# Ranking tokens in three column blocks, with expert 0's work spread over the counts

### What is the reference?

```python
capacity = ceil(T / E * 1.25)                     # 2048 / 8 * 1.25 = 320
probs = softmax(tokens @ router_w.T)
top1_idx, top1_prob = argmax(probs), max(probs)
order = lexsort((-top1_prob, top1_idx))           # within an expert: the likeliest first
pos_in_group = arange(T) - start[sorted_e]        # a token's rank within its expert
keep = pos_in_group < capacity
final_e = where(keep, top1_idx, 0)                # dropped tokens go to expert 0
for e in range(8):
    y = relu(tokens @ W1[e] + b1[e]) @ W2[e] + b2[e]
    out += where(final_e == e, y, 0)
```

### What was edited?

The columns are ranked in three blocks, of 8, 4 and 4 tiles, so there are 48 units of `compare` and `counts` in place of 32, over the same number of columns in all. `places` runs three times and has six instructions in place of nine; what doesn't depend on the rank (`kept`, the base of `slot`) is computed once ahead of the loop's places. GpSimd waits for the slots ahead of tiles 0, 8 and 12. Expert 0 has 13 units inside the loop in place of 6, evenly spread; the add of its first output chunk, `y0(0)`, follows compare 37 instead of the last one. Core of the diff:

```diff
+COLUMNS = [(0, 8), (8, 12), (12, 16)]
+COUNT_BANK = (2, 3, 1)
+RANKED = [(n, t) for n in range(len(COLUMNS)) for t in range(NT)]
...
-                    if t % TPB == 0:
-                        pool.wait_ge(S["slot"], t // TPB + 1)
+                    for n, (first, _) in enumerate(COLUMNS):
+                        if t == first:
+                            pool.wait_ge(S["slot"], n + 1)
...
-                    n, t = u // NT, u % NT
-                    first = TPB * n
-                    own = min(max(t - first, 0), TPB) * P
-                    rest_at = own + (P if t // TPB == n else 0)
+                    n, t = RANKED[u]
+                    first, last = COLUMNS[n]
+                    wide = P * (last - first)
+                    own = min(max(t - first, 0), last - first) * P
+                    rest_at = own + (P if first <= t < last else 0)
...
+                step(V.tensor_scalar(kept[:], best[:], float(E) - 0.5, None, ALU.is_lt))
+                step(V.tensor_scalar(slot[:], best[:], -float(CAP), float((E - 1) * CAP), ALU.mult, ALU.add))
+                V.tensor_tensor(slot[:], slot[:], trash[:], ALU.subtract)
...
-                    V.tensor_scalar(nz[:, h], rnk[:, h], float(CAP), None, ALU.is_lt)
-                    step(V.tensor_scalar(top[:, h], best[:, h], float(E) - 0.5, None, ALU.is_lt))
-                    step(V.tensor_tensor(nz[:, h], nz[:, h], top[:, h], ALU.mult))
-                    step(V.scalar_tensor_tensor(slot[:, h], best[:, h], -float(CAP), rnk[:, h], ALU.mult, ALU.add))
-                    step(V.scalar_tensor_tensor(slot[:, h], slot[:, h], float((E - 1) * CAP), trash[:, h], ALU.add, ALU.subtract))
+                    V.scalar_tensor_tensor(nz[:, h], rnk[:, h], float(CAP), kept[:, h], ALU.is_lt, ALU.mult)
+                    step(V.tensor_tensor(slot[:, h], slot[:, h], rnk[:, h], ALU.add))
                     step(V.tensor_tensor(slot[:, h], slot[:, h], nz[:, h], ALU.mult))
                     V.tensor_tensor(slot_i[:, h], slot[:, h], trash[:, h], ALU.add).then_inc(S["slot"], 1)
...
-                for u in range(NB * NT):
+                for u in range(len(RANKED)):
                     compare(u)
                     if u == NT + 2:
                         places(0)
-                    if u == 31:
+                    if u == 2 * NT + 2:
+                        places(1)
+                    if u == 2 * NT + 5:
                         y0(0)
-                places(1)
+                places(2)
...
-                for u in range(NB * NT):
+                for u in range(len(RANKED)):
                     counts(u)
-                    if u % 8 == 1 or u >= NT and u % 4 == 1:
+                    if done - 2 < 13 * (u + 1) // len(RANKED):
                         expert0(done)
                         done += 1
```

More of the change, by code:

```diff
@@ L132, in build @@
         top, esum, prob, best, rnk, nz, slot = (sb(f"r_{n}", [P, NT]) for n in ("top", "esum", "prob", "best", "rnk", "nz", "slot"))
+        kept = sb("r_kept", [P, NT])
         at_zero = sb("r_at_zero", [P, NT])
@@ L738, in compare @@
                     if u >= 4:
                         dve.wait_ge(S["count"], u - 3)
-                    mine, their = before[:, u % 4], prow[:, T * n:T * (n + 1)]
+                    mine, their = before[:, u % 4, 0:wide], prow[:, P * first:P * last]
                     if own > 0:
                         ins = V.tensor_scalar(mine[:, 0:own], their[:, 0:own], prob[:, t:t + 1], None, ALU.is_lt)
-                    if rest_at < T:
+                    if rest_at < wide:
                         ins = V.tensor_scalar(mine[:, rest_at:], their[:, rest_at:], prob[:, t:t + 1], None, ALU.is_le)
-                    if t // TPB == n:
+                    if first <= t < last:
@@ L746, in compare @@
                         ins = V.scalar_tensor_tensor(mine[:, own:rest_at], their[:, own:rest_at], prob[:, t:t + 1], earlier[:], ALU.subtract, ALU.is_lt)
                     ins.then_inc(S["before"], 1)
+                step(V.tensor_scalar(kept[:], best[:], float(E) - 0.5, None, ALU.is_lt))
+                step(V.tensor_scalar(slot[:], best[:], -float(CAP), float((E - 1) * CAP), ALU.mult, ALU.add))
+                V.tensor_tensor(slot[:], slot[:], trash[:], ALU.subtract)
                 def places(n):
-                    h = slice(TPB * n, TPB * (n + 1))
+                    first, last = COLUMNS[n]
+                    h = slice(first, last)
@@ L752, in places @@
                     dve.wait_ge(S["count"], NT * (n + 1))
-                    step(V.tensor_tensor(ex[:, h], bank[2 + n][:, 0:TPB * E].rearrange("p (t e) -> p t e", e=E), oh[:, h], ALU.mult))
+                    got = bank[COUNT_BANK[n]][:, 0:E * (last - first)]
+                    step(V.tensor_tensor(ex[:, h], got.rearrange("p (t e) -> p t e", e=E), oh[:, h], ALU.mult))
                     step(V.tensor_reduce(rnk[:, h], ex[:, h], AX.X, ALU.add))
-                    V.tensor_scalar(nz[:, h], rnk[:, h], float(CAP), None, ALU.is_lt)
@@ L1017, in counts @@
                 def counts(u):
-                    n, t = u // NT, u % NT
+                    n, t = RANKED[u]
+                    first, last = COLUMNS[n]
                     pe.wait_ge(S["before"], u + 1)
-                    for i in range(TPB):
-                        ins = mm(bank[2 + n][:, E * i:E * (i + 1)], before[:, u % 4, P * i:P * (i + 1)], ohb[:, t, :], start=t == 0 and i == 0, stop=t == NT - 1, skip_group_check=True)
+                    for i in range(last - first):
+                        ins = mm(bank[COUNT_BANK[n]][:, E * i:E * (i + 1)], before[:, u % 4, P * i:P * (i + 1)], ohb[:, t, :],
+                                 start=t == 0 and i == 0, stop=t == NT - 1, skip_group_check=True)
                     ins.then_inc(S["count"], 1)
```

### Where does the old version spend its time?

The page is one execution under the profiler, slowest core; times in us unless marked ns, Lnnn a source line. Parts: engine busy times, 40 slices in busy tenths (PEclk is TensorE's granted clock), DMA queues, the critical chain, the costliest instruction groups (busy, mean ns, idle before and its releaser), DMA issues.

```text
span 474.2 us, 10608 instructions
## 1 busy us (share of the span) xinstructions
PE 363.2 (77%) x4150; PEld 272.2 (57%) x4150; DVE 269.7 (57%) x688; ACT 227.9 (48%) x558; POOL 138.9 (29%) x239
## 2 busy tenths in 40 slices
PE   0757798599999956968899998068079698999960
PEld 0435576477777746855678776032077466777750
DVE  3485597488999967279906211333872897141112
ACT  2645698589999945421234441065543112344410
POOL 2544121112122142001660445360030026504460
PEclk9996899999999987565999999559655659999995
DMA  7799999988998977000114541600000001144416
GB/s 192 161 196 227 140 204 222 112 86 105 103 111 98 136 233 231 1 0 1 47 46 109 157 130 54 181 10 1 0 1 0 1 13 39 55 109 146 130 57 185
DMA packets 76909, 47.80 MB, mean 101 GB/s; under 512 B 44314, under 2 KB 72506, under 8 KB 76764
## 3 DMA queue, kind: packets, MB, share of 16 engines
q1 hardware_dynamic: 74508, 42.95, 47.0%
q0 software_dynamic: 2368, 4.41, 2.9%
HBM read 34.55 MB, written 16.35 MB: 107 GB/s over the span
## 4 chain that ended last, share of the span: by engine, by line
PE 42%; DVE 29%; DMA 12%; SPq 5%; issue 4%; ACT 4%; POOL 4%; POOLq 0%; DVEq 0%
PE psum L1080 7%; PE psum L1060 5%; DMA hidden<-in_padrow 5%; DVE ranking L744 5%; PE psum L905 5%; DVE ranking L742 4%; PE psum L899 3%; DVE pTa L647 3%; PE psum L925 3%; PE psum L1013 3%; PE psum L869 3%; DMA k_stack<-parts 2%; PE psum L1097 2%; PE psum L907 2%; PE psum L1004 2%
## 5 line engine op out<-in xcount | busy, mean ns | idle before, releaser
L463 ACT ACTIVATE pr<-psum,negm 128x192 f32<-128x192 f32 x256 | 86.9, 431 | 8.9 <-DVE negm L624 7.6
L624 DVE TENSOR_REDUCE negm<-psum 128x4 f32<-128x768 f32 x64 | 61.0, 955 | 21.0 <-PE psum L899 20.9
L410 POOL DMA_INDIRECT ex_out<-yg,number x42 | 39.4, 939 | 64.2 <-DVE yg L798 55.0
L405 POOL DMA_INDIRECT ex_in<-xn,slot_i x32 | 33.7, 1054 | 79.1 <-DVE slot_i L761 70.5
L510 ACT ACTIVATE hidden<-psum,b 128x512 f32<-128x512 f32 x32 | 22.0, 687 | 70.0 <-PE psum L1004 70.0
L647 DVE COPY pTa<-psum 128x512 f32<-128x512 f32 x64 | 43.8, 685 | 5.9 <-PE psum L907 4.1
L858 PE MATMUL psum<-ident,xn 128*128 128x128 f32 x64 | 16.4, 405 | 40.2 <-ACT xn L434 29.5
L899 PE MATMUL psum<-hidden,qt 113*64 113x192 bf16 x512 | 35.1, 263 | 15.2 <-DMA hidden<-in_padrow 13.2
L434 ACT ACTIVATE xn<-x,ln_shift,ln_rstd 128x128 f32<-128x128 f32 x64 | 26.3, 483 | 42.0 <-DVE ln_shift L591 41.9
L527 ACT ACTIVATE hidden<-psum,b 128x320 f32<-128x320 f32 x56 | 29.5, 527 | 34.6 <-PE psum L1060 34.0
L905 PE MATMUL psum<-ident,pr 128*128 128x128 f32 x256 | 43.0, 292 | 3.2 <-DVE pTa L647 2.7
(11 more groups left out here) (159 smaller groups left out, 641.6 us busy)
## 6 DMA issues: line engine op xcount, KB each, us to landing
hidden<-k_stack SPq DMA_DIRECT2D x32, 288.0 KB
w<-in_W SPq DMA_DIRECT2D x32, 256.0 KB, 3.1
qt<-q_stack SPq DMA_DIRECT2D x16, 192.0 KB
ex_in<-in_empty SPq DMA_DIRECT2D x2, 1128.8 KB, 9.7
hidden<-ex_out SPq DMA_DIRECT2D x8, 256.0 KB, 3.8
xg<-ex_in SPq DMA_DIRECT2D x28, 64.5 KB, 2.4
hidden<-in_band_k SPq DMA_DIRECT2D x4, 384.0 KB
q_stack<-parts SPq DMA_DIRECT2D x4, 384.0 KB, 6.0
```

Of the source, the lines that this page charges most:

```text
L405: nc.gpsimd.indirect_dma_start(ex_in[f], bass.IndirectOffsetOnAxis(ap=slot_i[:, t:t + 1], axis=0), xn[:, t, :], None).then_inc(S["scattere ...
L410: nc.gpsimd.indirect_dma_start(ex_out[f], bass.IndirectOffsetOnAxis(ap=number[0:m, e, j:j + 1], axis=0), yg[0:m, e % 2, j, :], None).then_ ...
L463: ins = nc.scalar.activation(pr[:, b, h, KEYS * p:KEYS * (p + 1)], bank[2 * b + h][:, KEYS * p:KEYS * (p + 1)], ACT.Exp, bias=negm[:, b, j ...
L624: V.tensor_reduce(negm[:, b, :].rearrange("p (h g) -> p h g", h=HALF), psum[:, 2 * b:2 * b + 2, 0:2 * KEYS].rearrange("p h (g k) -> p h g ...
```

### How fast was the old version?

| | |
|---|---|
| median of three runs | 474.78 us (474.70 to 477.93) |
| profiled execution | 476.04 us, span 474.2 us |
| TensorE busy | 363.2 us, 77% of the span |
| VectorE busy | 269.7 us, 57% |
| ScalarE busy | 227.9 us, 48% |
| GpSimd busy | 138.9 us, 29% |
| chain that ended last | TensorE 42%, VectorE 29%, DMA 12% |
| `compare` on that chain | L744 5%, L742 4% |

### What was predicted before the run?

Ranking, places, scatters and token reload were taken to end together with expert 0's tail, so tokens must come earlier. Later tokens and lost clock, 2 x (0.5 + 2) less 0.6, some 4 us, gave 478.5 us, between 470.5 and 485.

### Faster or slower?

The edit cost 0.93% of the run time.

The changed kernel takes 479.98 us (median of 20 runs, 476.86 to 481.97) against 475.19 us for the kernel before (20 runs): a ratio of 1.0093, 95% interval 1.0075 to 1.0111. That is 0.9% slower, some 4.4 us by the ratio (the two medians differ by 4.8 us).

A forecast was written before the change was run, and what follows sets the result against it.

The forecast's parts named there:

- A shorter tail of expert 0 brings nothing: Second layer, expert 0's tail on TensorE: as ranking and tail end together, shortening it gains nothing unless tokens come earlier.
- The last places come about 5 us later: End of the ranking: costlier compares and VectorE waiting for TensorE put the last places some 5 us later.
- a third set of places: In the ranking on VectorE: computing places a third time costs about 1.1 us.
- The tokens come 0.5 us later per layer: After the scatters: later last places eat the four saved scatters, so tokens come about 0.5 us later per layer.
- TensorE idles near 5 us before the tokens land: Between expert 0 and the tokens: TensorE runs out of expert 0 near 5 us before they land.
- The clock costs near 2 us per layer: First experts' work after the 5 us gap: TensorE's lowered granted clock costs near 2 us per layer.
- One of its two grounds: Clock evidence: granted clock 0.50 after the ranking's small gaps; 0.60 at full work after the gap before the row transposes.
- The first layer gets 0.6 us back: First expert layer: 0.6 us is regained, subtracted once from the total.
- The forecast of a much slower kernel: Ranking's first block at half clock: last count 3 us later per layer, 486 us; slower by over 1% had chance 0.36.
- The sum: Both expert layers: 2 x (0.5 + 2) less 0.6, some 4 us, giving 478.5 us.
- the four saved scatters: GpSimd after the last place: four scatters instead of eight, 1.26 us each, worth up to 5 us.

### Why was the prediction right, and which terms were off?

The cause of the slowdown is TensorE's clock. The change moves seven units of expert 0 from behind the last count into the ranking loop, but the experts' first tokens are transposed no more than 1.6 us earlier, so TensorE idles 3.0 us between expert 0 and the tokens in each layer, its granted clock falls from 1.00 to 0.50, and the first sixteen matmuls of experts 1 and 2 take 6.3 and 7.2 us in place of 4.65 and 4.85. Two runs show it from both sides. With four useless matmuls in the gap, and all else as changed, the clock stayed at 1.00 and the time fell from 479.98 to 475.63 us, level with the kernel before (ratio 1.0001, 0.9977 to 1.0025). With the kernel before left as it was but 4.0 us of expert 0's work left out in each layer, TensorE idled, its clock fell, and the kernel became slower, 480.43 us against 475.75 us (ratio 1.0101, 1.0077 to 1.0124); its trace shows 2.3 us of that behind the first compare, and where the rest arises is not shown.

The Trainium skill describes this in "TensorE: Matmul & The Clock Gate", section "HAM oscillation — how this bites in real kernels": where a tile's compute is shorter than the wait for the next data by DMA, and that wait is long enough, the array is throttled again and the next tile's matmuls start cold. The traces agree in kind: 3.02 us idle on the token DMA, then 0.50 while fully busy. In the shortened kernel a broken-up wait, with no piece above 1.8 us, was enough.

Point by point, the step of the prediction first:

- A shorter tail of expert 0 brings nothing, since the tokens arrive at the same time as its end: right, and too mild. By itself it made the kernel 1.0% slower.
- The last places come about 5 us later, as TensorE holds the ranking: right. The last slots were ready 37.1 and 35.9 us after the first compare, where they had been at 31.2 and 31.0. VectorE waited 4.4 and 3.5 us for TensorE inside the ranking (0.5 us in each layer before), and its compares took 29.1 and 28.7 us in place of 26.8 and 26.6. The forecast also charged 1.1 us for a third set of places. That cost did not appear: three short sets took about 3.3 us in all, as the two long ones had.
- The tokens come 0.5 us later per layer: the second expert's came 0.5 us later in the first layer and 1.1 us earlier in the second. Most of the latter is one reload DMA whose issue had taken 1.40 us in the trace before and took 0.43 us after. It took 0.43 us in the shortened kernel too, which ranks as the kernel before does. So in the second layer the term was mis-sized, and part of its 1.1 us belongs to one execution.
- TensorE idles near 5 us before the tokens land: about right by the second expert's tokens, whose transposes started 4.7 us after the end of expert 0 in both layers. The idle time in it was less, since the first expert's tokens came sooner: 3.0 us ahead of those, and 0.65 to 1.0 us ahead of the second expert's.
- The clock costs near 2 us per layer: 1.7 and 2.4 us in the sixteen matmuls, and 0.35 us in the transposes ahead of them. That is 2.0 and 2.7 us, right in the first layer and too low in the second. One of its two grounds was a misreading. The 0.60 over 4 us of full work, taken as the clock after a gap, is a clock on its way up: it had stood at 0.50 in every stretch from 342 us on, through work as well as gaps, and rose while the row transposes ran (kernel before; the columns are us, busy time of TensorE, its weight loads, VectorE, ScalarE and GpSimd, granted clock, DMA share and GB/s):

```profile
362.00:364.00 2.00, 1.62 (x5) 1.11 (x5) 1.15 (x5) 0.28 (x1) 0.00 (x0) 0.50 0.00 0
...
366.00:368.00 2.00, 2.00 (x11) 2.00 (x10) 0.34 (x1) 0.58 (x1) 0.00 (x0) 0.50 0.00 0
368.00:370.00 2.00, 2.00 (x9) 1.35 (x7) 0.99 (x2) 0.58 (x1) 0.00 (x0) 0.70 0.00 0
```

- The first layer gets 0.6 us back: about 0.3 us, where TensorE no longer waits for the fourth expert's tokens.
- No term stood for the three short instructions that the change puts ahead of the first compare (`kept` and the base of `slot`). They delay it by 0.5 us in each layer.
- The forecast of a much slower kernel had TensorE at half clock through the first block, with more units of expert 0 in it. The opposite was measured: with more work in the loop the clock rose sooner. From 382 to 386 us, in the second layer, it was 1.00 after and 0.50 before. So in these two traces the changed kernel has the full clock sooner inside the ranking and loses it behind expert 0.
- The sum: its terms add up to 4.4 us and would give 479.2 us on the base of 474.78; the forecast was put as some 4 us and 478.5 us. Measured were 4.4 us by the ratio and 479.98 us. That the sum comes so near is in part luck: the tokens were put 1.6 us too late in the second layer, the clock there 0.7 us too low, the time won back 0.3 us too high, and 1.0 us of new instructions was left out.

Where did the gain of the four saved scatters go? The last group of scatters starts 4.9 to 5.9 us later and is four scatters shorter, which at 1.26 us each are 5.0 us: the extra compares and the waits for TensorE have spent what the third block saves. Fewer units in the loop don't give it back: with ten in place of thirteen the last slots came 1.5 us earlier in the first layer and no earlier in the second, and the time was 476.71 us, no different from the kernel before (ratio 1.0018, 0.9989 to 1.0047).

### What carries over to other kernels?

Work that can run at any time is worth most directly ahead of a wait for a DMA: moved earlier, it leaves a gap. The gap may cost nothing by itself, since the data come when they come, and the matmuls behind it still pay for the clock that it lost. So before filler work is moved, compare its end with the arrival of what comes next, and read the granted clock of the stretch behind. Read stages from a common event inside the trace: here an untouched stage that happened to end 3.2 us sooner hid a loss of 4 us in the spans. A stretch read from that event also leaves out what the change adds ahead of it, 0.5 us here.

### What was not expected of the hardware?

Taking 4.0 us of matmuls per layer away made the median of the kernel before 4.7 us higher, and adding 3.4 us of useless ones per layer made that of the changed kernel 4.35 us lower. In the shortened kernel no single idle piece was longer than 1.8 us, with short matmuls between the pieces, and the granted clock fell to 0.50 all the same; in the kernel with three blocks and ten units in the loop pieces of 0.30 and 0.81 us left it at 1.00, and so did one of 0.82 us behind the useless matmuls.
